# Four attention layers in one kernel: the single-head layer loads a turned and split context that the first layer stored

### What is the reference?

```python
def reference(x, ctx_2048, ...):
    def _L1_xattn_ref(h_english, h_lojban, w_q, w_k, w_v, w_o, alpha):
        h = h_english.shape[-1]
        q = jnp.einsum('blh,oh->blo', h_english, w_q)
        k = jnp.einsum('bsh,oh->bso', h_lojban, w_k)
        v = jnp.einsum('bsh,oh->bso', h_lojban, w_v)
        scores = jnp.einsum('blh,bsh->bls', q, k) / jnp.sqrt(jnp.float32(h))
        probs = jax.nn.softmax(scores, axis=-1)
        context = jnp.einsum('bls,bsh->blh', probs, v)
        delta = jnp.einsum('blh,oh->blo', context, w_o)
        return h_english + alpha * delta
    ...
    x = _L0_xattn_ref(x, ctx_2048, mask_BxS2_bf1, ...)          # layer norm, 16 heads, then an MLP
    x = _L1_xattn_ref(x, ctx_2048, ...)                         # one head
    x = _L2_xattn_ref(x, ctx_2048, mask_Bx1xSxS2_ff0, ...)      # 32 query heads, 8 key heads
    x = _L3_xattn_ref(x, ctx_2048, mask_BxS2_bf1, ...)          # layer norm of the context, 16 heads
    return x
```

### What does the change do?

The first attention stage stores each batch's `cT`, both parts, into a new scratch of 8 x 128 rows of 2048 words (1 MB a batch). The store is issued once the last split of that context is done, behind the loads of the next rows and ahead of the stores of the queries and keys; ScalarE writes the next `cT` only when it has been read out. The single-head stage loads 1 MB a batch from there, into two buffers in turn, and has no turns and no splits of its own for the context; its loop has two batches in one round. The first of these loads is issued behind the weights and the first rows of `x`, whereas the first context rows were loaded ahead of the weights before. The turns of `x` use banks 7 and 5.

```diff
...
+    if L.get("c_out") is not None:
+        signals += "c_st "
...
+            if F and "c_st" in sem:
+                sp.wait_ge(sem["dve_T"], ahead(v, u))
+                sp.dma_start(L["c_out"][bass.ds(vf * P, P)].rearrange("p (h k s) -> p h k s", h=2, k=KC),
+                             cT[:].bitcast(F32)).then_inc(sem["c_st"], 16)
...
         bodies(sp, body)
+        if "c_st" in sem:
+            sp.wait_ge(sem["c_st"], 16 * NB)
...
                 high(v, u, "x", xT)
+                if "c_st" in sem:
+                    act.wait_ge(sem["c_st"], vf * 16 + 16)
                 high(v, u, "c", cT)
...
-def single_head_phase(nc, c, A, x_in, x_out, al):
+def single_head_phase(nc, c, A, x_in, x_out, c_split, al):
...
-    B_T = ((7, 6), (7, 5))
+    B_T = (7, 5)
...
-    xin, cin = al.sb("xin", [P, TT, D]), al.sb("cin", [P, TT, D])
-    xT, cT = al.sb("xT", [P, 2, KC, S], F32R), al.sb("cT", [P, 2, KC, S], F32R)
+    xin = al.sb("xin", [P, TT, D])
+    xT = al.sb("xT", [P, 2, KC, S], F32R)
+    cT2 = [al.sb(f"cT{i}", [P, 2, KC, S], F32R) for i in range(2)]
...
-        body(0, None, True, False, True)
-        with eng.Fori(0, NB - 2) as u:
-            body(u + 1, u, True, True, True)
-        body(NB - 1, NB - 2, True, True, False)
-        body(NB, NB - 1, False, True, False)
+        body(0, None, True, False, True, 0, 0)
+        with eng.Fori(0, NB // 2 - 1) as u:
+            body(u * 2 + 1, u * 2, True, True, True, 1, u)
+            body(u * 2 + 2, u * 2 + 1, True, True, True, 0, u + 1)
+        body(NB - 1, NB - 2, True, True, False, (NB - 1) % 2, (NB - 1) // 2)
+        body(NB, NB - 1, False, True, False, NB % 2, None)
...
 
     def sync(sp):
-        sp.dma_start(cin[:], rows_of(A["ctx_2048"], 0)).then_inc(sem["c_in"], 16)
+        def context(n, i):
+            sp.dma_start(cT2[i][:].bitcast(F32), c_split[bass.ds(n * P, P)].rearrange("p (h k s) -> p h k s", h=2, k=KC)
+                         ).then_inc(sem[f"c_in{i}"], 16)
+
         for n in "kqov":
             sp.dma_start(raw[n][:], A[names[n]].rearrange("(k p) n -> p k n", p=P)).then_inc(sem[f"w_in_{n}"], 16)
         sp.dma_start(alpha[:], A["L1_xattn_alpha"].partition_broadcast(P)).then_inc(sem["al_in"], 16)
         sp.dma_start(xin[:], rows_of(x_in, 0)).then_inc(sem["x_in"], 16)
-
-        def body(vf, vb, F, B, N):
+        context(0, 0)
+
+        def body(vf, vb, F, B, N, par, m):
             if N:
 
-                sp.wait_ge(sem["pe_T"], vf * (2 * TT) + 2 * TT)
+                sp.wait_ge(sem["pe_T"], vf * TT + TT)
                 sp.dma_start(xin[:], rows_of(x_in, vf + 1)).then_inc(sem["x_in"], 16)
-                sp.dma_start(cin[:], rows_of(A["ctx_2048"], vf + 1)).then_inc(sem["c_in"], 16)
+                if B:
+                    sp.wait_ge(sem["pe_V"], vb * TT + TT)
+                context(vf + 1, 1 - par)
...
-            if N:
-                for t in range(TT):
-                    high(vf + 1, 0, cT, t)
...
-            if N:
-                for t in range(TT):
-                    low(vf + 1, 0, cT, t)
...
     def tensor(pe):
-        def turn(n, which, src, t, behind):
-            if which == 0 and t == 0:
-
-                wait(pe, sem["dve_T"], n * (2 * TT) - 1 if behind is None else behind * (2 * TT) + (2 * TT + 3))
-            elif t == 0:
-
-                pe.wait_ge(sem["dve_T"], n * (2 * TT) + 1)
-            elif behind is not None:
-
-                pe.wait_ge(sem["dve_O"], behind * TT + (which + 1))
-            for k in range(KC):
-                last = nc.tensor.transpose(ps[:, B_T[which][t], k * P:(k + 1) * P], src[:, t, k * P:(k + 1) * P], ident[:])
-            last.then_inc(sem["pe_T"], 1)
-
-        def turn_all(n, which, behind=None):
-            pe.wait_ge(sem["x_in" if which else "c_in"], n * 16 + 16)
+        def turn_all(n, behind=None):
+            pe.wait_ge(sem["x_in"], n * 16 + 16)
             for t in range(TT):
-                turn(n, which, xin if which else cin, t, behind)
+                if behind is not None:
+                    if t == 0:
+
+                        pe.wait_ge(sem["dve_T"], n * TT - 1)
+                    else:
+
+                        pe.wait_ge(sem["dve_O"], behind * TT + TT)
+                elif not isinstance(n, int) or n > 0:
+                    pe.wait_ge(sem["dve_T"], n * TT)
+                for k in range(KC):
+                    last = nc.tensor.transpose(ps[:, B_T[t], k * P:(k + 1) * P], xin[:, t, k * P:(k + 1) * P], ident[:])
+                last.then_inc(sem["pe_T"], 1)
...
-        turn_all(0, 0)
         pe.wait_ge(sem["w_in_k"], 16)
         pe.wait_ge(sem["w_in_q"], 16)
         fold(raw["k"], raw["q"])
...
-        turn_all(0, 1)
+        turn_all(0)
         pe.wait_ge(sem["dve_a"], 2 * KC)
 
-        def body(vf, vb, F, B, N):
+        def body(vf, vb, F, B, N, par, m):
+            cT = cT2[par]
             if F:
-                pe.wait_ge(sem["dve_T"], vf * (2 * TT) + TT)
+                pe.wait_ge(sem[f"c_in{par}"], m * 16 + 16)
...
+                    if not F:
+                        pe.wait_ge(sem["dve_O"], (vb - 1) * TT + (t + 1))
...
-            if N:
-                turn_all(vf + 1, 0, vb)
             if F:
                 pe.wait_ge(sem["dve_G"], vf * 2 + 2)
-                pe.wait_ge(sem["dve_T"], vf * (2 * TT) + 2 * TT)
+                pe.wait_ge(sem["dve_T"], vf * TT + TT)
...
             if N:
-                turn_all(vf + 1, 1, vb)
+                turn_all(vf + 1, vb)
...
+        c_split = scratch("context_split", (NB * P, 2 * KC * S))
...
-        run(single_head_phase(nc, c, A, hid[1], hid[2], places("l1", {})))
+        run(single_head_phase(nc, c, A, hid[1], hid[2], c_split, places("l1", {})))
...
```

More of the change, by code:

```diff
@@ L1296, in single_head_phase @@
     negmax, sums, rcp, fac = (al.sb(n, [P, TT]) for n in ("negmax", "sums", "rcp", "fac"))
-    sem = {n: al.sem(n) for n in ("w_in_q w_in_k w_in_v w_in_o al_in x_in c_in xres_in out_st pe_wt act_wt pe_a act_a dve_a pe_T act_T dve_T pe_G act_G "
+    sem = {n: al.sem(n) for n in ("w_in_q w_in_k w_in_v w_in_o al_in x_in c_in0 c_in1 xres_in out_st pe_wt act_wt pe_a act_a dve_a pe_T act_T dve_T pe_G act_G "
                                   "dve_G pe_V act_V dve_V pe_S dve_max act_exp pe_PT act_PT dve_PT pe_O dve_O dve_rc dve_fac").split()}
@@ L1331, in scalar, with high @@
     def scalar(act):
-        def high(n, which, dst, t):
-            act.wait_ge(sem["pe_T"], n * (2 * TT) + (which * TT + t + 1))
-            nc.scalar.activation(dst[:, HI, :, t * P:(t + 1) * P], ps[:, B_T[which][t], :].rearrange("p (k s) -> p k s", k=KC),
+        def high(n, t):
+            act.wait_ge(sem["pe_T"], n * TT + (t + 1))
+            nc.scalar.activation(xT[:, HI, :, t * P:(t + 1) * P], ps[:, B_T[t], :].rearrange("p (k s) -> p k s", k=KC),
                                  ACT.Copy).then_inc(sem["act_T"], 1)
@@ L1340, in high_folded @@
                 nc.scalar.activation(dst[:, HI, k], ps[:, k, :], ACT.Copy, scale=scale).then_inc(sem["act_a"], 1)
-        for t in range(TT):
-            high(0, 0, cT, t)
         high_folded(0, a1, D ** -0.5)
@@ L1350, in scalar @@
         for t in range(TT):
-            high(0, 1, xT, t)
-        def body(vf, vb, F, B, N):
+            high(0, t)
+        def body(vf, vb, F, B, N, par, m):
             for i in range(2):
@@ L1378, in body, with low @@
                 for t in range(TT):
-                    high(vf + 1, 1, xT, t)
+                    high(vf + 1, t)
         bodies(act, body)
     def vector(dve):
[L1384 to L1387, removed]
+        def low(n, t):
+            dve.wait_ge(sem["act_T"], n * TT + (t + 1))
+            nc.vector.tensor_tensor(xT[:, LO, :, t * P:(t + 1) * P], ps[:, B_T[t], :].rearrange("p (k s) -> p k s", k=KC),
+                                    xT[:, HI, :, t * P:(t + 1) * P], ALU.subtract).then_inc(sem["dve_T"], 1)
         def low_folded(i, dst, scale):
@@ L1393, in low_folded @@
                                                ALU.mult, ALU.subtract).then_inc(sem["dve_a"], 1)
-        for t in range(TT):
-            low(0, 0, cT, t)
         low_folded(0, a1, D ** -0.5)
@@ L1399, in vector, with body @@
         for t in range(TT):
-            low(0, 1, xT, t)
+            low(0, t)
         dve.wait_ge(sem["al_in"], 16)
-        def body(vf, vb, F, B, N):
+        def body(vf, vb, F, B, N, par, m):
             for i in range(2):
@@ L1436, in body @@
                 for t in range(TT):
-                    low(vf + 1, 1, xT, t)
+                    low(vf + 1, t)
         bodies(dve, body)
     def tensor(pe):
-        def turn(n, which, src, t, behind):
-            if which == 0 and t == 0:
-                wait(pe, sem["dve_T"], n * (2 * TT) - 1 if behind is None else behind * (2 * TT) + (2 * TT + 3))
-            elif t == 0:
-                pe.wait_ge(sem["dve_T"], n * (2 * TT) + 1)
-            elif behind is not None:
```

(19 more changed lines are left out.)

### Where does the old version spend its time?

How to read it: one execution, slowest core, us unless ns; L and a number is a source line. 1 busy time by engine, 2 the same in 40 slices (tenths; PEclk the granted TensorE clock), 3 DMA queues, 4 the chain that set the end, 5 groups by cost and what they waited for, 6 DMA issues and landing times. The chain is left out here.

```text
span 1912.2 us, 34859 instructions
## 1 busy us (share of the span) xinstructions
PE 1730.8 (91%) x11889; PEld 1408.3 (74%) x11889; DVE 1060.2 (55%) x2932; ACT 958.5 (50%) x2488; POOL 281.9 (15%) x248
## 2 busy tenths in 40 slices
PE   4999999989999999699957899999998499999997
PEld 3787777768888888479956777777775377788885
DVE  5666666564422221134435778888887366666654
ACT  3656555553222222123225777777775156656563
POOL 3111111031321210000010001111012411111100
PEclk9999999999999999799977999999999699999999
DMA  6645555543101010313335233443431455545542
GB/s 200 171 144 165 158 165 167 153 157 126 66 1 66 0 45 0 132 66 121 110 106 146 69 94 102 108 108 74 97 80 50 160 166 160 166 154 165 166 138 83
DMA packets 129183, 220.20 MB, mean 115 GB/s; under 512 B 12397, under 2 KB 47690, under 8 KB 129098
## 3 DMA queue, kind: packets, MB, share of 16 engines
q1 hardware_dynamic: 129098, 219.09, 38.1%
HBM read 153.96 MB, written 65.08 MB: 115 GB/s over the span
## 5 line engine op out<-in xcount | busy, mean ns | idle before, releaser
L531 ACT ACTIVATE l_Pb<-ps,l_negmax 128x256 f32<-128x256 f32 x512 | 235.6, 473 | 205.1 <-DVE l_negmax L659 205.1
L636 DVE COPY l_PTb<-ps 128x512 f32<-128x512 f32 x256 | 176.3, 689 | 269.3 <-PE ps L875 269.0
L875 PEld LDWEIGHTS ps<-ident,l_Pb 128*128 128x128 f32 x2048 | 223.1, 142 | 109.9 <-issue 96.4
L875 PE MATMUL ps<-ident,l_Pb 128*128 128x128 f32 x2048 | 283.7, 282 | 6.1 <-DVE l_PTb L636 4.8
L528 ACT ACTIVATE l_Pb<-l_Pb,l_negmax 128x256 f32<-128x256 f32 x512 | 218.5, 497 | 95.8 <-DVE l_negmax L654 95.3
L825 PE MATMUL ps<-l_xT,l_wq 128*128 128x256 f32 x1152 | 215.5, 308 | 19.5 <-DVE l_E L715 6.1
L825 PEld LDWEIGHTS ps<-l_xT,l_wq 128*128 128x128 f32 x1152 | 166.4, 198 | 32.8 <-DVE l_E L715 12.8
L654 DVE CUSTOM_DVE_ANT_0 l_Pb<-ps,l_maskN 128x256 f32<-128x256 f32 x512 | 187.1, 419 | 1.0 <-issue 0.9
L1227 PE MATMUL ps<-mlp_w,mlp_gT 128*128 128x512 f32 x768 | 185.8, 391 | 0.0
L1210 PE MATMUL ps<-mlp_xT,mlp_w 128*128 128x512 f32 x768 | 183.0, 389 | 1.3 <-DVE mlp_xT L1148 1.3
L516 ACT ACTIVATE l_PTb<-ps 128x512 f32<-128x512 f32 x256 | 151.5, 592 | 58.9 <-PE ps L875 56.8
(11 more groups left out here) (167 smaller groups left out, 2402.3 us busy)
## 6 DMA issues: line engine op xcount, KB each, us to landing
split<-l_E SPq DMA_DIRECT2D x64, 512.0 KB, 2.7
l_st<-split SPq DMA_DIRECT2D x128, 256.0 KB
l_cin<-in_ctx SPq DMA_DIRECT2D x32, 512.0 KB, 5.2
l_st<-split SPq DMA_DIRECT2D x128, 128.0 KB
hidden<-l_xo SPq DMA_DIRECT2D x24, 512.0 KB, 3.1
l_xin<-hidden SPq DMA_DIRECT2D x24, 512.0 KB, 4.3
l_xres<-hidden SPq DMA_DIRECT2D x24, 512.0 KB, 4.6
l_qst<-split SPq DMA_DIRECT2D x96, 128.0 KB
```

Of the source, the lines that this page charges most:

```text
L531: last = nc.scalar.activation(Pb[:, t, h], ps[:, B_A + t, (h % 2) * S:(h % 2 + 1) * S], ACT.Exp, bias=negmax[:, t, h:h + 1], accum_out=sum ...
L636: nc.vector.tensor_copy(PTb[:, sp_[1] % 2, 1, 2 * p:2 * p + 2, :], ps[:, B_PT + 1, :].rearrange("p (h s) -> p h s", h=2)).then_inc(sem["dv ...
L875: last = nc.tensor.transpose(ps[:, B_PT + kt, hh * S + t * P:hh * S + (t + 1) * P], Pb[:, t, 2 * p + hh, kt * P:(kt + 1) * P], ident[:])
```

### What were the times without the change?

| What | Before |
|---|---|
| time, median of 3 | 1916.13 us (1912.95 to 1917.52) |
| the profiled execution | 1913.98 us, span 1912.2 us |
| granted TensorE clock, mean | 0.965 |
| TensorE (PE) busy | 1730.8 us, 91% |
| VectorE (DVE) busy | 1060.2 us, 55% |
| ScalarE (ACT) busy | 958.5 us, 50% |
| SyncE's DMA queue | 219.09 MB, 38.1% of 16 engines |
| read from HBM, written to it | 153.96 MB, 65.08 MB |

### What did the forecast say?

TensorE was taken to bound the kernel where the change acts; 7.2 us in the single-head loop plus 1.4 us at its head, less 0.5 us for crowding, gave 1908.0 us, between 1902.0 and 1914.0 us.

### Did it help?

About level: a run takes 0.39% less time than it did.

The changed kernel takes 1907.72 us (median of five executions, 1905.69 to 1912.83), and the kernel before 1916.41 us (1912.95 to 1919.03) in the same series. The ratio is 0.9961, with a 95% interval from 0.9943 to 0.9978: between 4 and 11 us faster.

The account below looks back on a forecast made before the run.

Parts of the forecast that it names:

- The bound: Single-head loop: TensorE is the limit, busy 20.00 of 20.00 us; ScalarE and VectorE lose two evictions each but have room.
- The loop's term: Single-head loop: eight context turns a batch hold TensorE 1.03 us; seven groups in the saturated loop save 7.2 us.
- The head's term: Head of the single-head stage: 512 KB no longer ahead of the weights saves 1.4 us at 365 GB/s; turns hide.
- The store: First attention stage: 1 MB stored per batch takes about 3 us at 365 GB/s; TensorE is expected not to see it.
- crowding: First attention stage: 0.5 us taken off the gain for the added store.
- the worst case: First attention stage: store delays split queries and keys, TensorE waits 3 us in eight batches, 24 us lost; slower 0.07.
- 60 us a batch and 15 us between the stores: First attention stage: the four groups' stores follow some 15 us apart in a 60 us batch, leaving the new store room.
- The sum: Whole kernel: loop 7.2 us and head 1.4 us give 8.6 us gained, before 0.5 us is taken off.

### Why was the prediction right?

**The main cause.** The kernel became about 7.5 us faster (ratio 0.9961, 0.9943 to 0.9978; 1916.41 to 1907.72 us by the medians) because TensorE, which is busy for 20.00 of 20.00 us in the loop of the single-head stage, no longer turns the context there. The batch period fell from 19.12 to 18.24 us; over seven batches that is 6.2 us. With eight turns a batch put back on TensorE alone, and their splits left out, the period was 19.12 us again and the time 1913.81 us, at an equal granted clock 5.9 us (+-1.5) above the changed kernel. The remaining 1.4 us or so lies at the head of that stage, where 512 KB no longer go ahead of the weights.

**The bound, right.** The prediction held that TensorE is the limit in that loop and that ScalarE and VectorE have room. Taking away four splits a batch did nothing by itself: the kernel with the turns back and no splits ran at the old period.

**The loop's term, right in kind, too large in size.** It was put at 7 x 1.03 = 7.2 us, and is 7 x 0.88 = 6.2 us. 1.03 us is how long the row of eight turns lasts in the timeline, to the modelled end of the last one. But in the kernel before the first turn starts at 838.88 us and the scores start at 839.67 us, while the last turn is still shown as running. What the group costs here is the distance between starts: the turns start 109 ns apart, (1.03 - 0.27) / 7, and eight of them make 0.87 of the 0.88 us. Only 0.79 us of this stands ahead of the scores. The other 0.08 us stands in the scores, which take 2.87 us from their start to the next group's behind the values, but 2.95 us behind turns; this was seen with the turns taken out and with them put back. By the Trainium skill, page "TensorE: Matmul & The Clock Gate", section "Back-to-back issue gap", the spacing in a stream of weight loads and matmuls is set by both, overlapped, and is about 81 ns for 128 columns. The trace agrees in kind, not in the figure: here a turn of 128 columns lasts 272 ns, and the next starts 109 ns behind its start.

**The head's term, right as far as the traces can tell.** It was put at 1.4 us: the 512 KB at 365 GB/s, with the turns hidden in the wait for the second weight. The time from the MLP's last product to the first fold was 17.0 and 15.9 us in two traces with 512 KB of context ahead of the weights, and 15.0, 15.2 and 15.2 us in three with nothing ahead, which is 1.4 us on the mean. With 1 MB ahead of the weights and no turns at all there it was 17.3 us in one trace, 2.2 us more, which points to the bytes, though 365 GB/s would give 2.9 us. Two traces that differ by 1.1 us among themselves don't fix that term closely.

**The store, right in outcome, with less room than was reckoned.** The prediction took off 0.5 us for crowding and gave 24 us as the worst case; neither showed. With only this store added, and nothing else changed, the kernel took 1916.31 us, ratio 1.0005 (0.9993 to 1.0017). In the trace of the changed kernel, between 66 and 370 us no wait of TensorE is put down to a transfer; these are all its waits of that stretch:

```profile
PE ps L957 <- ACT l_OTs L519: 5.3, 9, 0.6
PE ps L803 <- DVE l_V L709: 3.3, 6, 0.6
```

The kernel before shows 5.3 and 3.2 us for the same two. The store took 8.3 us from issue to landing, not the 3 us that the prediction estimated from the rate of the first loads; it is issued at the start of a batch, right behind 1 MB of loads, and ScalarE, which waits for it at the batch's end, shows no wait for it.

The prediction also reckoned with 60 us a batch and 15 us between the stores of the four groups of queries and keys. 60 us is the length of the window that it read. In the kernel before the first group's store is issued at 204.69 us in one batch and at 250.13 us in the next, 45.4 us apart, and the groups follow each other by about 10 us. So the new store has not landed when the first group's store is issued, and it does delay it: the load that waits for that group was issued 2.70 us behind it before (204.69 to 207.39), 3.14 us in the changed kernel (206.53 to 209.67) and 3.76 us with the store alone (204.50 to 208.26). TensorE did not wait for any of it.

**The sum.** 6.2 + 1.4 = 7.6 us, where the prediction had 8.6 less 0.5. That the forecast of 1908.0 us came within 0.3 us of the median is luck in part. The medians moved by 8.7 us and, at an equal granted clock, the kernels differ by 7.0 us (+-1.3). Part of the agreement is the clock that the executions were granted: each 0.001 of it is worth 1.25 us.

**What stays open.** The profiled execution of the changed kernel lost 2.2 us in the first batch of the first stage and 4.3 us in its last ones. Most of the first loss falls at half clock: TensorE is 0.2 us behind the kernel before at 49 us and 1.8 us at 52 us, and it is busy all through in both. Windows of the kernel after, then of the kernel before (length, engines' busy us, granted clock, DMA share, GB/s):

```profile
50.00:53.00 3.00, 3.00 (x16) 3.00 (x16) 0.82 (x2) 2.12 (x9) 0.00 (x0) 0.50 0.41 166
```

```profile
50.00:53.00 3.00, 3.00 (x25) 2.87 (x24) 1.52 (x3) 1.96 (x9) 0.00 (x0) 1.00 0.46 168
```

Why the clock was low there wasn't settled. In that window it was 0.50 to 0.58 in all three traces that hold both parts of the change (the changed kernel, the one with the turns put back, and the one with the context loaded ahead of the weights), and they are 1.8 to 2.9 us behind at 66 us; it was 1.00 in the two that hold one part, which are not behind. The mean clock of all executions doesn't follow that (0.9624 before, 0.9632 with the store alone, 0.9632 after), so chance is likely. But the intervals leave room for a loss of this size where both parts meet: by the ratios the new single-head stage without the store (0.9947, 0.9929 to 0.9964) is 2.7 us ahead of the whole change, and at an equal clock the two are 0.3 us apart (+-1.5). The loss in the last batches was at most 0.9 us in every other trace; its cause is open too.

### What carries over to other kernels?

Where TensorE is never idle, take the price of a group of matmuls from the distance between their starts, or from the period of the loop, and not from the length of its row. An intermediate that an earlier stage has already made can be stored and loaded again for nothing where transfers have slack and two buffers give the load a whole batch to land; the work saved counts in full only in the stage whose limit it was, and the loads at a stage's head are best ordered by which of them is waited for first. When kernels differ by less than a per cent, compare stretches at the full clock, or many executions at an equal mean clock, and not two profiled spans.

### What did the runs show of the hardware?

- The granted clock differed from one execution to the next of the same kernel, from 0.960 to 0.968 in the kernel before, and the time went with it: 1.25 us for each 0.001. That spread (1909.83 to 1921.98 us) is larger than the change that was measured.
- Raising the DMA engines' share from 0.56 to 0.64 in the first attention stage, by stores of 1 MB a batch, left TensorE's progress between 66 and 370 us the same to within 0.1 us.
- Turns of 128 by 128 in fp32 last 272 ns each in the trace but start 109 ns apart at the full clock, so eight of them cost 0.88 us of a busy TensorE and not the 1.03 us of their row.
